# Capsule passes 2 and 3 of a graph network: VectorE's sums and inverses of exponentials, and GpSimd's additions, in another place of their queues

## The chip, the cores and the metric

The kernel runs on one core of one Trainium2 chip. The metric is the device time of one execution in microseconds (us), the median of several runs. TensorE (PE), VectorE (DVE), ScalarE (ACT), GpSimd (POOL) and the DMA queue of SyncE (SP) each work through a queue of their own in order, and wait for each other by semaphores that count finished instructions.

## The reference

Four graph layers follow each other on 6250 nodes with 128 features and 100000 edges sorted by target: two graph convolutions, a capsule layer, a mean layer and an edge layer. The change lies in the capsule layer, of which this is the reference:

```python
xc = _l2norm(x.reshape(num_node, NUM_CAPS, dpc))   # 8 capsules of 16 features
z = xc[src]
u = xc
for _ in range(NITER):                             # 3 passes
    p = jnp.einsum('ecd,ecd->ec', z, u[trg])
    p = jax.nn.softmax(p / TAU, axis=1)            # over the 8 capsules of an edge
    msg = z * p[:, :, None]
    u = jax.ops.segment_sum(msg, trg, num_segments=num_node)
    u = _l2norm(u + xc)
```

## The kernel before

The edges are cut into 196 chunks of 512 (four tiles of 128 edges), the nodes into 49 blocks of 128. Every pass over the edges goes through the same 244 steps; a step is one chunk against one block of target nodes. There are seven passes (CONV1, CONV2, CAPS1, CAPS2, CAPS3, MEAN, EDGE). The change touches CAPS2 and CAPS3 alone, the second and third turn of the loop above.

In these two passes one step goes through all engines. TensorE gathers u for the step's edges by 12 bf16 matrix multiplications (L1025) into one of two PSUM buffers `ps_u`. VectorE multiplies by z (`zu`, L1840; z lies in the buffer `ring`, which SyncE's queue refills from HBM) and sums over the 16 features of a capsule (`logit`, L1851). ScalarE takes the exponential (`prob`, L1325). For two steps together, a pair, VectorE sums the eight exponentials of an edge (`sum_pair`, L1818, 128x64 to 128x8) and inverts the sums in place (`invert_pair`, L1826). GpSimd multiplies the pair's exponentials by the inverses (the shares `prob_n`, L866), then each step's z by its shares (the messages, L532, into four buffers, `msg` 0 to 2 and `before`). TensorE adds a step's messages up per target node with the one-hot matrix of the step (L975, in the buffers `ps_sum` 0 and 1, `ps_a`, `ps_b`), ScalarE copies that sum to SBUF (L1344, into `next_row`, `next_block` and two parts of `iota`), and GpSimd adds it to the node's running sum in `x` (L858).

What runs when is set by the order in which each engine's body function writes its instructions for iteration k. TensorE: u of step k, then the message sum of step k-4. VectorE: `zu` of step k-1; in odd iterations `sum_pair` of steps k-3 and k-2; `logit` of step k-1; in odd iterations `invert_pair`. A pair so begins with an even step and ends with an odd one. ScalarE: exponential of step k-1, the step's one-hot matrix in fp32 (L1329), the issue of a load of one-hot matrices that are needed later, the copy of the sum of step k-4. GpSimd: in even iterations the shares of steps k and k+1, then the message of step k, then the addition of step k-3.

`sum_pair` waits for the exponential of step k-2 (`prob_ready`), whose `logit` VectorE wrote as its last instruction of the iteration before. `zu` waits for u (`u_ready`) and for its chunk of z (`landed`), and has a few register instructions of VectorE's sequencer ahead of it, which compute where the chunk lies. `logit` waits for its own `zu`, `invert_pair` for its own sums.

The steps run partly in loops and partly in written-out rounds of four. In each of the two passes VectorE's and GpSimd's loops do 12 steps a turn, TensorE's and ScalarE's 8. Near the start and the end of a pass VectorE and ScalarE also carry the normalising of the node blocks (`piece_work`: squares, roots, divisions, splitting into bf16 parts), in written-out rounds.

Of the kernel before, what the change touches and what calls it, by code (L numbers as in the profile page):

```python
# [6 lines left out]
P = 128  # L7
# [3 lines left out]
TILES = 4  # L11
# [23 lines left out]
HOTS = 4  # L35
LOADED = 8
CAPS = 8
# [83 lines left out]
def build(nc, x_in, src_in, staged_in, dst_in, dst_rows_in, row_last_in, last_row_in, last_col_in, attr_rows, w1, b1, w2, b2, w_mean, b_mean,  # L121
          w_edge, b_edge, w_out, b_out, gamma, beta, out):
    fp32, bf16, i32, u8 = mybir.dt.float32, mybir.dt.bfloat16, mybir.dt.int32, mybir.dt.uint8
    ALU = mybir.AluOpType
# [5 lines left out]
    with ctx:  # L130
# [41 lines left out]
        prob = sb("prob", [P, HOTS, TILES * CAPS])  # L172
        prob_n = sb("prob_n", [P, HOTS, TILES * CAPS])
        psums = sb("psums", [P, HOTS, TILES])
# [628 lines left out]
        @block.gpsimd  # L803
        def _(pool):
            nc.gpsimd.memset(WE_attr[:, :, :], 0.0).then_inc(consts_ready, 1)
            nc.gpsimd.memset(attr_t[:, :, :], 0.0).then_inc(consts_ready, 1)
            nc.gpsimd.iota(iota[:, :], pattern=[[1, 256]], base=0, channel_multiplier=0,
                           allow_small_or_imprecise_dtypes=True).then_inc(consts_ready, 1)
            nc.gpsimd.iota(node_id[:, :], pattern=[[P, NB]], base=0, channel_multiplier=1,
                           allow_small_or_imprecise_dtypes=True).then_inc(consts_ready, 1)  # L810
            nc.gpsimd.iota(sign_shift, pattern=[[-2 * P, NB]], base=1, channel_multiplier=-2,
                           allow_small_or_imprecise_dtypes=True).then_inc(consts_ready, 1)
            nc.gpsimd.memset(half_rows, DST_ROWS / 2.0).then_inc(consts_ready, 1)
            nc.gpsimd.iota(iota_c[:, :], pattern=[[P, 2]], base=0, channel_multiplier=1,
                           allow_small_or_imprecise_dtypes=True).then_inc(consts_ready, 1)
            nc.gpsimd.memset(ones[:, :], 1.0).then_inc(consts_ready, 1)
            nc.gpsimd.memset(next_row[:, :], 0.0).then_inc(ident_ready, 1)
            nc.gpsimd.memset(next_block[:, :], 0.0).then_inc(ident_ready, 1)
            nc.gpsimd.memset(ident[:, :], 0.0).then_inc(ident_ready, 1)
            nc.gpsimd.memset(ident16[:, :], 0.0).then_inc(ident_ready, 1)  # L820
            pool.wait_ge(ident_ready, 4)
            for m, base in ((ident, 0), (ident16, 0), (next_row, -1), (next_block, P - 1)):

                nc.gpsimd.affine_select(out=m[:, :], in_=m[:, :], compare_op=ALU.not_equal, fill=1.0,
                                        base=base, pattern=[[-1, P]], channel_multiplier=1)\
                  .then_inc(ident_ready, 1)
            for q in range(GROUPS):
                if q in SIGN_GROUPS:
                    pool.wait_ge(sign_rows_found, q // 2 + 1)
                else:  # L830
                    pool.wait_ge(rows_found, q // 2 + 1)
                for b in blocks_in(q):
                    nc.gpsimd.indirect_dma_start(
                        out=near(b), out_offset=None, in_=dst_rows_in,
                        in_offset=bass.IndirectOffsetOnAxis(ap=found_i[:, b:b + 1], axis=0))\
                      .then_inc(near_in[q], 16)
            pool.wait_ge(src_loaded, 16)

            def messages(m, past=None):

                G = STEPS * (CAPS1 + m)

                def body(s, k, chunk, have):
                    if have(0):
                        make(s, k, chunk)
                    if have(3):
                        add(s.back(3), k - 3, chunk(3))

                def add(s, k, chunk):
                    place = block_of(s, chunk) * P  # L850
                    if not s.fixed:
                        place = pool.snap(place)
                    if s.fixed and (s + 0) % PIECE == 0 and s + 0 < PIECES * PIECE:
                        pool.wait_ge(acc_started, PIECES + thirds_before(m, (s + 0) // PIECE + 1))
                    pool.wait_ge(step_added, s + G)
                    pool.wait_ge(sum_out, s + (G + 1))
                    to = x_flat[:, ds(place, P)]
                    nc.gpsimd.tensor_tensor(to, sums_out[k % len(sums_out)], to, ALU.add)\  # L858
                      .then_inc(step_added, 1)

                def make(s, k, chunk):
                    if k % 2 == 0:
                        at = k % HOTS
                        pool.wait_ge(exp_inverted, s + (G + 2))
                        pool.wait_ge(msg_ready, s + (G - 2))
                        nc.gpsimd.tensor_tensor(  # L866
                            prob_n[:, at:at + 2, :].rearrange("p i (t c) -> p (i t) c", c=CAPS),
                            prob[:, at:at + 2, :].rearrange("p i (t c) -> p (i t) c", c=CAPS),
                            psums[:, at:at + 2, :].rearrange("p i t -> p (i t)").unsqueeze(2)
                            .to_broadcast([P, 2 * TILES, CAPS]), ALU.mult).then_inc(share_ready, 2)  # L870
                    if m == 1 and s.fixed and s + 0 < 2:

                        pool.wait_ge(step_summed, s + (G - 1))
                    else:
                        pool.wait_ge(step_summed, s + (G + 1 - len(messages_at)))
                    pool.wait_ge(share_ready, s + (G + 1))
                    message(nc.gpsimd, k % len(messages_at), chunk(0), prob_n[:, k % HOTS, :]).then_inc(msg_ready, 1)
                over_steps(pool, ENGINE.Pool, body, 3, LONG, PIECE_HEAD, behind=past, tail=m == 2)
                return body, 3

            for n, p in enumerate(GATHERS):
                before_this = CHUNKS * p
                slots = SLOTS[p]
                if before_this:
                    pool.wait_ge(slot_free, before_this)
                if p in (CONV1, MEAN):
                    pool.wait_ge(table_stored, 16 * len(CUTS) * (1 if p == CONV1 else 2))
                else:
                    pool.wait_ge(rows_stored, 16 * WINDOWS * (CONV2, CAPS1, EDGE).index(p) + 16 * WINDOWS)
                for c in range(CHUNKS):  # L890
                    if c in STAGED[p]:
                        continue
                    if c >= slots:

                        pool.wait_ge(slot_free, before_this + c + 1 - slots)
                    for t in range(tiles_of(c)):
                        nc.gpsimd.indirect_dma_start(  # L897
                            out=slot(p, c % slots)[:, t * P:(t + 1) * P], out_offset=None, in_=tables[p],
                            in_offset=bass.IndirectOffsetOnAxis(ap=src[:, c * TILES + t:c * TILES + t + 1], axis=0))\
                          .then_inc(rows_in[c % slots], 16)  # L900
                if p == CAPS1:
                    messages(2, messages(1))

            for i, g in enumerate(SCALAR_ENDS):
                pool.wait_ge(out_scaled, i + 1)
                at = slice(g * GROUP, (g + 1) * GROUP)
                nc.gpsimd.tensor_tensor(acc[:, at, :], acc[:, at, :], h[:, at, :], ALU.add).then_inc(out_ready, 1)
# [503 lines left out]
        def _(dve):  # L1411
# [370 lines left out]
            def caps_pass(n, p, past=None):  # L1782
# [5 lines left out]
                def body(s, k, chunk, have):  # L1788
# [41 lines left out]
                        hot(s, k, chunk(0), p)  # L1830
                    if have(far) and p == CAPS1:
                        sum_exps()
                    if have(near):

                        place = ring_at(chunk(near))
                        if not s.fixed:
                            place = dve.snap(place)
                        dve.wait_ge(landed, in_range(chunk(near)) + (1 + CHUNKS * p))
                        dve.wait_ge(u_ready, s + (G + 1 - near))
                        V.tensor_tensor(zu[:, one, :], ps_u[one][:, :],  # L1840
                                        ring_flat[:, ds(place, TILES * P)], ALU.mult)\
                         .then_inc(zu_ready, 1)
                    if whole_pair:
                        sum_pair()
                    if have(far) and p == CAPS1:
                        invert()
                    if have(near):
# [5 lines left out]
                         .then_inc(logit_ready, 1)  # L1853
                    if have(far) and p == CAPS1:
                        share()
                    if whole_pair:
                        invert_pair()
                    if have(lag) and p == CAPS1:
                        add_step(s.back(lag), k - lag, chunk(lag), p, caps_sums[p])
                    if have(far) and p == CAPS1:  # L1860
# [195 lines left out]
```

## Time and profile before

| | |
|---|---|
| median of 3 runs | 8107.24 us (8091.14 to 8114.17) |
| the profiled execution | 8097.29 us, its span 8095.2 us |
| busy share of the span | PE 52%, DVE 47%, ACT 21%, POOL 56% |
| capsule passes 2 and 3 | from 4280 to 5245 us of the span |
| in their loops | DVE 77%, ACT 53%, POOL 85% busy |

The shares of the whole span are means over passes with different limits. In the first two and last two passes GpSimd's indirect gathers and SyncE's queue fill the time (the chain that ended last has SyncE's queue for 10% of the span), and TensorE, VectorE and ScalarE are each busy for half or less; capsule passes 2 and 3 gather nothing from the node tables, and there all engines are close to full. The change is read from that stretch.

### The profile page before, as it was taken

The numbers are of one execution on the slowest core, as the hardware profiler recorded it, in microseconds if no ns is written. First come the engines' busy times: TensorE is split into PE (matmuls) and PEld (weight loads), VectorE is DVE, ScalarE is ACT, GpSimd is POOL, SyncE is SP. The second block draws the span as 40 slices with busy tenths as digits, with TensorE's granted clock in tenths as the row PEclk, the third lists the DMA queues.
The fourth block names the chain that finished last, engine by engine and source line by source line (L and its number), as shares of the span: only waits on it lengthen the run. The fifth ranks groups of instructions, "written<-read, shape, count | busy, mean of one in ns | idle before, by whom it ended". The sixth has DMA issues, their size and how long they took to land. (4 is left out here: it accounts for less than half of the span.)

```text
span 8095.2 us, 136883 instructions
## 1 busy us (share of the span) xinstructions
PE 4172.6 (52%) x27588; PEld 3663.0 (45%) x27589; DVE 3792.1 (47%) x9468; ACT 1659.6 (21%) x4108; POOL 4508.1 (56%) x5150
## 2 busy tenths in 40 slices
PE   0444444344444445555558989734455543555554
PEld 0334343343333334444557888724444442343343
DVE  3222222244444455555568787833333344444445
ACT  2000000011111132222235565501111112111112
POOL 5455555455555545555557888745555545555553
PEclk9665666666566667777779999956666676777777
DMA  3111111111111133333337878611111111111112
GB/s 93 47 51 50 52 52 50 45 50 50 50 50 49 50 100 122 124 123 118 124 128 235 250 229 250 199 51 50 49 51 51 50 48 45 52 52 50 52 51 74
DMA packets 462305, 702.25 MB, mean 87 GB/s; under 512 B 95985, under 2 KB 218110, under 8 KB 461778
## 3 DMA queue, kind: packets, MB, share of 16 engines
q0 software_dynamic: 125680, 259.25, 12.3%
q10 hardware_dynamic: 210816, 255.92, 9.8%
q1 hardware_dynamic: 125538, 184.63, 7.2%
q14 instruction: 242, 1.98, 0.1%
q8 instruction: 29, 0.48, 0.0%
HBM read 506.20 MB, written 189.54 MB: 86 GB/s over the span
## 5 line engine op out<-in xcount | busy, mean ns | idle before, releaser
L897 POOL DMA_INDIRECT u_parts<-table,src x3080 | 2913.3, 946 | 2634.4 <-SPq L684 1647.5
L975 PE MATMUL ps_sum<-u_parts,onehot 128*128 x2928 | 681.3, 407 | 1089.4 <-SPq L745 932.6
L975 PE MATMUL ps_u<-u_parts,onehot 128*128 x2928 | 634.9, 389 | 1096.5 <-SPq L745 822.0
L975 PEld LDWEIGHTS ps_sum<-u_parts,onehot 128*128 128x128 f32 x2928 | 601.0, 304 | 1171.9 <-issue 1171.5
L897 POOL DMA_INDIRECT ring<-table,src x774 | 739.6, 956 | 667.5 <-SPq L684 405.7
L975 PEld LDWEIGHTS ps_u<-u_parts,onehot 128*128 128x128 f32 x2928 | 566.2, 290 | 1152.8 <-issue 1152.6
L1531 DVE SCALAR_TENSOR_TENSOR onehot<-dst,minus_row,beside 128x512 f32<-128x512 f32 x1100 | 817.1, 744 | 332.7 <-issue 290.0
L975 PEld LDWEIGHTS ps_sum<-msg,onehot 128*128 128x128 f32 x4896 | 748.2, 227 | 473.6 <-issue 212.0
L975 PE MATMUL ps_sum<-msg,onehot 128*128 128x128 f32 x4896 | 806.8, 317 | 275.9 <-DVE msg L532 212.5
L1840 DVE TENSOR_TENSOR zu<-ps_u,ring 128x512 f32<-128x512 f32 x732 | 503.2, 687 | 729.4 <-remote 490.4
L1053 PE MATMUL ps_u<-WE_attr,attr_t 128*128 128x512 f32 x488 | 348.6, 804 | 541.7 <-ACT attr_t L1385 417.8
L1094 ACT ACTIVATE wide_t<-ps_a 128x512 f32<-128x512 f32 x244 | 144.3, 591 | 2062.6 <-PE ps_a L934 1234.2
L1025 PE MATMUL ps_u<-u_parts,hots 128*128 x5856 | 508.1, 241 | 109.4 <-issue 61.1
L1851 DVE TENSOR_REDUCE logit<-zu 128x32 f32<-128x512 f32 x732 | 500.5, 684 | 11.1 <-issue 0.2
L1025 PEld LDWEIGHTS ps_u<-u_parts,hots 128*128 128x128 bf16 x5856 | 428.3, 109 | 154.7 <-issue 139.9
L1546 DVE TENSOR_TENSOR acc<-ps_sum,acc 128x128 f32 x488 | 140.3, 288 | 725.8 <-PE ps_sum L975 328.5
L1546 DVE TENSOR_TENSOR acc<-ps_u,acc 128x128 f32 x244 | 70.9, 291 | 788.9 <-PE ps_u L975 438.8
L532 POOL TENSOR_TENSOR msg<-ring,prob_n 128x512 f32<-128x512 f32 x366 | 389.3, 1064 | 56.0 <-POOL prob_n L866 48.7
L1954 DVE TENSOR_TENSOR zu<-ps_u,u_parts 128x512 f32<-128x512 f32 x244 | 168.1, 689 | 498.4 <-SPq L745 204.0
L1053 PEld LDWEIGHTS ps_u<-WE_attr,attr_t 128*128 128x128 f32 x488 | 96.8, 247 | 564.2 <-ACT attr_t L1385 341.3
L934 PE MATMUL ps_a<-ident,wide 128*128 128x128 f32 x976 | 231.2, 383 | 208.9 <-DVE wide L1962 113.2
L1393 ACT ACTIVATE msg<-zu 128x512 f32<-128x512 f32 x244 | 153.1, 627 | 780.1 <-DVE zu L1954 466.1
(224 smaller groups left out, 6659.0 us busy)
## 6 DMA issues: line engine op xcount, KB each, us to landing
ring<-z_rows SPq DMA_DIRECT2D x392, 256.0 KB, 3.7
ring<-table SPq DMA_DIRECT2D x6144, 0.5 KB
hot_rows<-hots ACTq DMA_DIRECT2D x244, 256.0 KB
hots<-hot_rows ACTq DMA_DIRECT2D x244, 256.0 KB, 3.5
z_rows<-ring SPq DMA_DIRECT2D x196, 256.0 KB
u_parts<-table,src POOLq DMA_INDIRECT x3080
table<-hots ACTq DMA_DIRECT2D x122, 256.0 KB
wide<-hot_rows ACTq DMA_DIRECT2D x122, 256.0 KB, 3.5
```

The costliest lines, as they stand in the source:

```text
L532: return eng.tensor_tensor(messages_at[buf].rearrange("p (c d) -> p c d", d=CAP_DIM), ring_flat[:, ds(ring_at(chunk), TILES * P)].rearrang ...
L897: nc.gpsimd.indirect_dma_start(out=slot(p, c % slots)[:, t * P:(t + 1) * P], out_offset=None, in_=tables[p], in_offset=bass.IndirectOffset ...
L934: last = nc.tensor.transpose(ps_a[:, t * P:(t + 1) * P], win_in[:, t, :], ident[:, :])
L975: last = nc.tensor.matmul(sums[k % len(sums)][:, 0:P], lhsT=(onehot[:, k % HOTS, :, :] if hots_of is None else hots_of)[:, t, :], rhs=rows ...
L1025: last = nc.tensor.matmul(ps_u[(k - back) % 2][:, t * P:(t + 1) * P], lhsT=hot_pairs[at][:, 1, t * P:(t + 1) * P], rhs=parts[:, i * P:(i + ...
L1053: nc.tensor.matmul(ps_u[k % 2][:, :], lhsT=attr_t[:, k % 2, :], rhs=WE_attr_flat, start=True, stop=True).then_inc(attr_mm, 1)
L1393: nc.scalar.activation(msg[:, (k - 1) % 2, :], zu[:, (k - 1) % 2, :], ACT.Gelu)\
L1531: V.scalar_tensor_tensor(out=buffers[k % len(buffers)], in0=per_row(dst[:, ds(chunk * TILES, TILES)], [P, TILES, P]), scalar=minus_row0[:, ...
L1546: V.tensor_tensor(to, sums[k % len(sums)][:, 0:P], to, ALU.add)\
L1840: V.tensor_tensor(zu[:, one, :], ps_u[one][:, :], ring_flat[:, ds(place, TILES * P)], ALU.mult)\
L1851: V.tensor_reduce(logit[:, one, :], zu[:, one, :].rearrange("p (c d) -> p c d", d=CAP_DIM), AX, ALU.add)\
L1954: V.tensor_tensor(zu[:, one, :], ps_u[one][:, :], ring_of(EDGE)[:, ds(ring_at(chunk(1), EDGE), TILES * P)], ALU.add)\
```

## The change

In `caps_pass` of VectorE the sums of a pair stand ahead of `zu` in the same iteration instead of behind it, and the inverses stand between `zu` and `logit` instead of behind `logit`. In `messages` of GpSimd the shares get a function of their own, and in even iterations the addition of step k-3 stands between the shares and the first message instead of behind that message. In odd iterations GpSimd's order is as before. No instruction is added, dropped or changed in size.

```diff
@@ GpSimd, messages(m) @@
                 def body(s, k, chunk, have):
+                    if have(0) and k % 2 == 0:
+                        scale_pair(s, k)
+                    if have(3) and k % 2 == 0:
+                        add(s.back(3), k - 3, chunk(3))
                     if have(0):
                         make(s, k, chunk)
-                    if have(3):
+                    if have(3) and k % 2:
                         add(s.back(3), k - 3, chunk(3))
...
@@ VectorE, caps_pass(n, p) @@
+                    if whole_pair:
+                        sum_pair()
                     if have(near):
...
                          .then_inc(zu_ready, 1)
                     if whole_pair:
-                        sum_pair()
+                        invert_pair()
                     if have(far) and p == CAPS1:
                         invert()
...
                     if have(far) and p == CAPS1:
                         share()
-                    if whole_pair:
-                        invert_pair()
```

`scale_pair` is the code that opened `make` in even iterations; it waits for the inverses (`exp_inverted`), and the message behind it for the shares (`share_ready`).

VectorE's queue in the loop of a pass, two steps of before: the first `zu` and `logit` belong to an odd step, the second to the even step behind it (`psums` holds the sums and then the inverses of the pair before that even step; REGISTER_ALU and ISA are the sequencer's own instructions ahead of `zu`).

```order
L1840 TENSOR_TENSOR zu<-ps_u,ring 128x512
L1851 TENSOR_REDUCE logit<-zu 128x32
L1838 REGISTER_ALU x2
L1839 REGISTER_ALU
L1840 ISA
L1840 TENSOR_TENSOR zu<-ps_u,ring 128x512
L1818 TENSOR_REDUCE psums<-prob 128x8
L1851 TENSOR_REDUCE logit<-zu 128x32
L1826 RECIPROCAL psums<-psums 128x8
```

The same place of the changed kernel (lines lie some 7 to 9 further down).

```order
L1849 TENSOR_TENSOR zu<-ps_u,ring 128x512
L1860 TENSOR_REDUCE logit<-zu 128x32
L1825 TENSOR_REDUCE psums<-prob 128x8
L1847 REGISTER_ALU x2
L1848 REGISTER_ALU
L1849 ISA
L1849 TENSOR_TENSOR zu<-ps_u,ring 128x512
L1833 RECIPROCAL psums<-psums 128x8
L1860 TENSOR_REDUCE logit<-zu 128x32
```

The sums moved from behind the even step's `zu` to ahead of its register instructions, and the inverses from behind its `logit` to ahead of it.

GpSimd's queue in the loop, one pair of before (`prob_n` are the shares, `msg` the messages, `x` the running sums).

```order
L866 TENSOR_TENSOR prob_n<-prob,psums 128x64
L876 REGISTER_ALU
L532 ISA
L532 TENSOR_TENSOR msg<-ring,prob_n 128x512
L858 ISA
L858 TENSOR_TENSOR x<-iota,x 128x128
L532 ISA
L532 TENSOR_TENSOR before<-ring,prob_n 128x512
L858 ISA
L858 TENSOR_TENSOR x<-next_row,x 128x128
```

The same place of the changed kernel.

```order
L870 TENSOR_TENSOR prob_n<-prob,psums 128x64
L862 ISA
L862 TENSOR_TENSOR x<-iota,x 128x128
L883 REGISTER_ALU
L532 ISA
L532 TENSOR_TENSOR msg<-ring,prob_n 128x512
L532 ISA
L532 TENSOR_TENSOR before<-ring,prob_n 128x512
L862 ISA
L862 TENSOR_TENSOR x<-next_row,x 128x128
```

The first addition moved from behind the pair's first message to ahead of it; the rest stands as it did.

## Rows read from the trace of the kernel before

**Rows 1.** Busy time by stretch: length, then each engine's (instructions), PEclk, DMA

```profile
4385.23:4702.12 316.89, 290.35 (x3362) 273.88 (x3361) 243.88 (x507) 167.39 (x509) 267.82 (x420) 1.00 0.82 251
4864.49:5181.50 317.01, 290.13 (x3362) 273.89 (x3361) 243.59 (x507) 168.33 (x509) 267.87 (x420) 1.00 0.81 251
4702.12:4864.49 162.37, 137.91 (x1522) 126.39 (x1522) 141.42 (x283) 109.81 (x287) 131.94 (x190) 0.99 0.73 223
```

**Rows 2.** Waits of GpSimd, 4280 to 5245: total us, times, longest

```profile
POOL prob_n L866 <- issue: 82.5, 114, 3.4
POOL msg L532 <- POOL prob_n L866: 48.7, 211, 0.3
```

**Rows 3.** Timeline, GpSimd in the loop: start, us, engine, line, operation [idle before, releaser]

```profile
4555.36 0.30 POOL L866 TENSOR_TENSOR prob_n<-prob,psums 128x64 f32<-128x64 f32 x1
...
4556.89 0.46 POOL L858 TENSOR_TENSOR x<-next_block,x 128x128 f32 x1
4557.31 1.06 POOL L532 TENSOR_TENSOR msg<-ring,prob_n 128x512 f32<-128x512 f32 x1
...
4558.98 0.30 POOL L866 TENSOR_TENSOR prob_n<-prob,psums 128x64 f32<-128x64 f32 x1 [0.20 <-issue]
4559.49 1.06 POOL L532 TENSOR_TENSOR msg<-ring,prob_n 128x512 f32<-128x512 f32 x1 [0.22 <-POOL prob_n L866]
```

**Rows 4.** Timeline, TensorE's weight loads in the loop, the message sum

```profile
4560.60 0.97 PEld L975 LDWEIGHTS ps_a<-msg,onehot 128*128 128x128 f32 x8 [0.34 <-POOL msg L532]
```

**Rows 5.** Timeline, VectorE in the loop, an odd step and the even one

```profile
4555.70 0.69 DVE L1840 TENSOR_TENSOR zu<-ps_u,ring 128x512 f32<-128x512 f32 x1 [0.62 <-PE ps_u L1025]
4556.43 0.69 DVE L1851 TENSOR_REDUCE logit<-zu 128x32 f32<-128x512 f32 x1
4557.32 0.69 DVE L1840 TENSOR_TENSOR zu<-ps_u,ring 128x512 f32<-128x512 f32 x1 [0.20 <-PE ps_u L1025]
4557.93 0.21 DVE L1818 TENSOR_REDUCE psums<-prob 128x8 f32<-128x64 f32 x1
4558.06 0.68 DVE L1851 TENSOR_REDUCE logit<-zu 128x32 f32<-128x512 f32 x1
4558.65 0.19 DVE L1826 RECIPROCAL psums<-psums 128x8 f32<-128x8 f32 x1
```

**Rows 6.** Timeline, VectorE where its loop turns round

```profile
4561.36 0.68 DVE L1851 TENSOR_REDUCE logit<-zu 128x32 f32<-128x512 f32 x1
...
4563.60 0.69 DVE L1840 TENSOR_TENSOR zu<-ps_u,ring 128x512 f32<-128x512 f32 x1 [1.45 <-issue]
4564.41 0.69 DVE L1851 TENSOR_REDUCE logit<-zu 128x32 f32<-128x512 f32 x1
```

**Rows 7.** Timeline, ScalarE in the loop: exponentials and a copied sum

```profile
4544.15 0.22 ACT L1325 ACTIVATE prob<-logit 128x32 f32<-128x32 f32 x1
...
4545.52 0.28 ACT L1344 ACTIVATE next_block<-ps_sum 128x128 f32<-128x128 f32 x1 [0.61 <-ACT onehot L1329]
4545.69 0.22 ACT L1325 ACTIVATE prob<-logit 128x32 f32<-128x32 f32 x1
...
4557.15 0.23 ACT L1325 ACTIVATE prob<-logit 128x32 f32<-128x32 f32 x1 [0.38 <-DVE logit L1851]
```

**Rows 8.** Timeline, VectorE: sums that could not start before the exponential

```profile
4546.00 0.22 DVE L1818 TENSOR_REDUCE psums<-prob 128x8 f32<-128x64 f32 x1
...
4734.05 0.68 DVE L1840 TENSOR_TENSOR zu<-ps_u,ring 128x512 f32<-128x512 f32 x1
4736.20 0.22 DVE L1818 TENSOR_REDUCE psums<-prob 128x8 f32<-128x64 f32 x1 [1.47 <-issue]
```

**Rows 9.** Timeline, VectorE: zu behind a wait of its own, first and last

```profile
4289.39 0.69 DVE L1840 TENSOR_TENSOR zu<-ps_u,ring 128x512 f32<-128x512 f32 x1 [0.43 <-DVE ps_c L1722]
...
5234.36 0.69 DVE L1840 TENSOR_TENSOR zu<-ps_u,ring 128x512 f32<-128x512 f32 x1 [0.43 <-DVE x L1741]
```

**Rows 10.** GpSimd's additions: times, ns least, median, most

```profile
L858 POOL TENSOR_TENSOR x<-iota,x x244: 449/457/1147, 4294.5 to 5244.8; 128x128 f32 x122
```

More of the change, by code:

```diff
@@ L859, in add, with scale_pair @@
                       .then_inc(step_added, 1)
-                def make(s, k, chunk):
[L862 to L870, printed above, removed]
+                def scale_pair(s, k):
+                    at = k % HOTS
+                    pool.wait_ge(exp_inverted, s + (G + 2))
+                    pool.wait_ge(msg_ready, s + (G - 2))
+                    nc.gpsimd.tensor_tensor(
+                        prob_n[:, at:at + 2, :].rearrange("p i (t c) -> p (i t) c", c=CAPS),
+                        prob[:, at:at + 2, :].rearrange("p i (t c) -> p (i t) c", c=CAPS),
+                        psums[:, at:at + 2, :].rearrange("p i t -> p (i t)").unsqueeze(2)
+                        .to_broadcast([P, 2 * TILES, CAPS]), ALU.mult).then_inc(share_ready, 2)
+                def make(s, k, chunk):
                     if m == 1 and s.fixed and s + 0 < 2:
```

## The prediction, made before the changed kernel ran

> **What bounds the kernel now.** I read the slices first: the change touches only the stretch from 4280 to 5245 us, so whatever it does is some per cent of 965 us. Then busy time by stretch. The loops of the two passes take 316.89 and 317.01 us [rows 1]; GpSimd runs five instructions a pair, so its 420 are 84 pairs in each, 3.773 us a pair. The other 76 of the 244 pairs lie in written-out rounds, half of them around the border of the passes (190 instructions, 38 pairs in 162.4 us, 4.27 us each) [rows 1]. TensorE's clock stands at its upper level, 2.4 GHz, in the loops [rows 1]. No engine is full there: GpSimd 85%, VectorE 77%, TensorE's weight loads 86%. So a chain of waits sets the pace, and the waits say which. GpSimd loses 82.5 us ahead of the shares and 48.7 us between shares and first message [rows 2]. The profile names nothing for the 82.5 us ("issue"), but the timelines do: the inverse at 4558.65 lasts 0.19 us, and 0.14 us behind its end the shares start [rows 3, 5]. GpSimd waits for inverses, and TensorE for the message behind them (0.34 us, [rows 4]). The inverse is late because VectorE does the even step's `zu` and `logit` around it: `zu` 4557.32, sums 4557.93, `logit` 4558.06, inverse 4558.65 [rows 5], while the exponential that the sums need had started at 4557.15 and taken 0.23 us [rows 7].
>
> **The inverses come earlier.** Exponential to sums takes 0.31 us where nothing else holds the sums (4545.69 to 4546.00, [rows 7, 8]), so here they could start at 4557.46. If `zu` followed them by as little as `logit` does now (0.13 us, [rows 5]), it would start at 4557.59, and the inverse, 0.61 us behind it as the sums are now, at 4558.20: 0.45 us earlier.
>
> **GpSimd's addition** costs nothing by its length: it fills the 0.22 us in which the message waits for its shares [rows 3]. Shares to first message is 0.51 us now (4558.98 to 4559.49); with the addition between it is 0.26 + 0.42 = 0.68 (0.30 less the 0.04 by which neighbours overlap; 4556.89 to 4557.31) [rows 3]. So the first message is 0.17 us later behind its shares, the second one 0.25 us earlier (0.68 + 1.02 against 0.51 + 1.02 + 0.42). The addition itself waits for nothing new: it needs the copied sum of step k-3, and ScalarE copies that ahead of the exponential of step k+1, without which the shares cannot start. What queues behind it is the message, and behind that TensorE's sum. If the registers ahead of the addition are not covered, it is up to 0.2 us more.
>
> **VectorE's new place to wait.** The sums now stand directly behind the odd step's `logit`, and need the exponential of that very `logit`. Today `zu` of the even step covers this trip to ScalarE and back; afterwards nothing does, and `zu`, `logit`, the next odd step and TensorE's use of `ps_u` queue behind the wait. This closes a circle through VectorE and ScalarE, whose length no earlier inverse can shorten. From the even step's `zu` on:
> - `zu` to `logit`: 0.73 us (4555.70 to 4556.43) [rows 5];
> - `logit` to its exponential: 0.72 us (4556.43 to 4557.15) [rows 5, 7];
> - that exponential to the odd step's: at least 1.54 us (4544.15 to 4545.69), because a one-hot matrix, the issue of a load and a copied sum lie between on ScalarE [rows 7]; VectorE's own way to it is shorter;
> - exponential to sums: 0.31 us [rows 7, 8];
> - sums to the next even `zu`: not in the trace. The lower end is 0.13 us, as sums to `logit` [rows 5]; the upper end 0.43 us: where VectorE has waited for its own last result and the register instructions ahead of `zu` then run uncovered, `zu` starts 0.42 to 0.43 us behind that result, twelve times in the stretch, the first and last in [rows 9]. Afterwards exactly this stands there: a wait, the short sums (0.21 us), the registers, `zu`. I take 0.37 us, near the upper end, because the 0.43 holds some 0.09 us of wake-up that the 0.31 has already, and the sums go ahead.
>
> The sum is 0.73 + 0.72 + 1.54 + 0.31 + 0.37 = 3.67 us a pair. Once in six pairs VectorE's loop turns round between an even `logit` and the odd `zu`: 2.24 us there (4561.36 to 4563.60), 0.81 to `logit` [rows 6], then 0.72 + 0.31 + 0.37, and 0.73 ahead of it: 5.18 us. The mean over six pairs is (5 x 3.67 + 5.18) / 6 = 3.92 us, against 3.77 now; with 0.13 us it is 3.68, with 0.43 us 3.98. For 168 pairs that is +25 us (-15 to +35). This is a floor: what disturbs it from outside (TensorE's and GpSimd's loop turns, a late chunk) adds to it, as today's 3.77 lies above its own chain. I add 0.02 us a pair, 3 us. What covered the trip so far is the even `zu` of 0.69 us; GpSimd's gain goes into its own idle time.
>
> **The written-out rounds.** Where node blocks are normalised, a piece of that work behind the odd `logit` mostly covers the trip, and the pace there (4.27 us a pair, VectorE 87% busy [rows 1]) is not set by inverses. But where ScalarE comes late, VectorE's `zu` now runs inside the wait: at 4734.05 `zu`, then 1.47 us idle until the sums at 4736.20 [rows 8]. Ten times the sums of these pairs wait like that; each will have the 0.7 us of `zu` behind the wait instead of in it: +7 us at most, more if registers follow. Against it stand earlier inverses, by up to 0.7 us, on pairs that are seldom bound by them: at most 0.2 us x 76 = -15 us. I take +5 us (-15 to +15).
>
> GpSimd's additions last 449 ns at least, 457 in the median and 1147 at most [rows 10]; the long ones lie in this stretch, and 14 of those that move ahead of a first message are longer by 0.48 us, which then delays that message: bounds 0 to +7 us, and I take none of it, as TensorE waits there for other things too. The Trainium skill has a rule on who slows whom (SBUF — State Buffer, Who interferes with whom): a VectorE instruction with two SBUF inputs contends with a GpSimd instruction that reads SBUF. By it the whole 7 us would be paid; the sums and inverses, of one SBUF input, would do nothing to GpSimd.
>
> **Sum.** +25 + 3 + 5 = +33 us on the profiled execution's 8097.3 us: 8130. The median of the runs shown is 10 us higher, 8107.2, which gives 8140. I name **8136 us**; 0.3% (24 us) is about what a measurement of this kernel can tell from no change.
>
> **Rivals.**
> *The wait is nearly free.* The sequencer works the registers off behind the short sums, and `zu` follows in 0.13 us. The circle is then 3.68 us and gains 0.09 us a pair: -15 us, with the rounds -15 to 0: 8085 to 8105. For it: back-to-back instructions of VectorE follow without a gap [rows 5]. Against it: twelve places where they did not [rows 9]. The Trainium skill says of a semaphore between VectorE instructions that it costs nothing extra (VectorE: DVE Perf Modes, The DRAIN you can't avoid); by that sentence this rival would hold. Rows 9 show 0.43 us behind a wait where register instructions follow.
> *Faster, by the chain through GpSimd.* If VectorE's stop stays covered by its waits for TensorE (0.62 and 0.20 us, [rows 5]) and ScalarE keeps up, what counts is the inverse 0.45 us earlier less the message 0.17 later: 0.28 us on a chain that comes back every second pair (a message is summed behind u of four steps later), 0.14 x 244 = -34 us: 8065 to 8075. It decides from a circle of VectorE and ScalarE below 3.4 us; above that it cannot. The 1.54 us on ScalarE speak against it.
> *Slower still.* The wait for the exponential falls on `zu` where TensorE needs the buffer at once, so that TensorE's stalls and the circle add up instead of covering each other: 0.4 us a pair instead of 0.15, +65 us or more: 8165 to 8190.
> *It moves nothing.* Both effects stay in idle time: 8097 to 8107.
>
> **Chances.** Forecast 0.62 (slower 0.55, within 0.3% 0.07); wait nearly free 0.18 (within 0.16, faster 0.02); faster by GpSimd's chain 0.07; slower still 0.08; nothing 0.05. So slower by over 0.3% 0.63, within 0.28, faster 0.09. The range 8085 to 8168 takes in the forecast with both ends of sums to `zu`, the rounds' bounds, and the nearly free wait; it leaves out most of the two outer rivals.
>
> **What would show it.** Right: the loops' pairs lengthen to 3.9 us; GpSimd's wait between shares and message is gone but its wait ahead of the shares stays or grows; VectorE has a new idle time ahead of the sums (0.3 us or more, on ScalarE's exponential) and 0.15 to 0.2 us ahead of the even `zu`; its waits for u shrink. Wrong: sums to `zu` of 0.13 us, or pairs of the loop at 3.7 us or less, or exponentials that follow each other in under 1.5 us in the loop.

## The result, and the profile after

The changed kernel takes **8176.44 us** (median of 9 runs, 8161.86 to 8192.35) against 8107.06 (10 runs, 8091.14 to 8114.17): a ratio of 1.0088, 95% interval 1.0076 to 1.0100. The forecast was 8136 us, with a range up to 8168. So the direction held and the size did not: 69 us more in the median, where 29 were forecast (33 on the profiled execution).

The profiled execution took 8170.64 us (span 8168.8), 73.4 more than before. Here is the busy time of the whole stretch from GpSimd's first shares of CAPS2 to the last of CAPS3, in the kernel before and then in the changed one (columns as in rows 1):

```profile
4280.28:5239.67 959.39, 852.44 (x9690) 797.82 (x9691) 765.41 (x1578) 544.41 (x1561) 792.88 (x1212) 0.99 0.77 238
```

```profile
4297.60:5326.48 1028.88, 874.01 (x9690) 804.35 (x9691) 790.79 (x1579) 550.63 (x1561) 794.44 (x1212) 0.99 0.72 222
```

The stretch grew by 69.5 us; the other 3.9 lie in passes that the change does not touch. From here on this length, first shares to last, is called the span of the two passes. The profiled executions of all kernels in this document differ by up to 95 us in their other passes (7136 to 7231 us), which no kernel here changes, so the spans are the better measure of what a change does. Each kernel has one profiled execution, so how well a span repeats was not measured, and differences of a few microseconds between spans are not certain. The same pairs as in rows 1, in the changed kernel (loop, loop, border):

```profile
4409.35:4750.29 340.94, 298.68 (x3357) 275.08 (x3358) 248.59 (x507) 169.33 (x507) 267.78 (x420) 1.00 0.76 232
4924.29:5263.95 339.66, 298.66 (x3358) 275.63 (x3359) 248.56 (x507) 169.35 (x507) 267.78 (x420) 1.00 0.75 233
4750.29:4924.29 174.00, 140.09 (x1526) 128.32 (x1524) 149.73 (x283) 111.55 (x285) 132.96 (x190) 0.98 0.70 210
```

Against 316.89, 317.01 and 162.37 us [rows 1] that is +24.1, +22.6 and +11.6; the pairs ahead of the first loop and behind the second bring the other 11.2. So **46.7 us were lost in the loops** (84 pairs each, 4.05 us a pair instead of 3.77) **and 22.8 in the 76 pairs of the other windows.** TensorE's clock stood at its upper level, 2.4 GHz, in the loops before and after.

Where the engines wait in these passes: first VectorE's view of waits (total us, times, longest), then GpSimd's.

```profile
DVE psums L1825 <- ACT prob L1332: 125.0, 198, 3.0
DVE zu L1849 <- issue: 61.6, 203, 1.5
DVE zu L1849 <- PE ps_u L1032: 17.0, 14, 1.4
```

```profile
POOL prob_n L870 <- ACT next_row L1351: 102.5, 92, 2.5
...
POOL msg L532 <- POOL prob_n L870: 1.1, 4, 0.3
```

VectorE has a new wait, ahead of the sums, 198 times and 125 us; its waits for u are nearly gone (17.0 us, 100.1 before). GpSimd no longer waits between shares and first message (1.1 us instead of 48.7, [rows 2]), and waits all the more ahead of the shares: 257.9 us under all the names that the profile gives this wait, 136.9 before. The profile names a copied sum of ScalarE as the releaser, but what ends last is the inverse: in the quiet pair below it ends at 4546.98, and the shares start 0.14 us later, at 4547.12, as in the kernel before. VectorE's timeline of one quiet pair and of a turn-round, which answers to rows 5 and 6:

```profile
4543.18 0.69 DVE L1860 TENSOR_REDUCE logit<-zu 128x32 f32<-128x512 f32 x1
4543.79 0.68 DVE L1849 TENSOR_TENSOR zu<-ps_u,ring 128x512 f32<-128x512 f32 x1
4544.50 0.69 DVE L1860 TENSOR_REDUCE logit<-zu 128x32 f32<-128x512 f32 x1
4545.75 0.22 DVE L1825 TENSOR_REDUCE psums<-prob 128x8 f32<-128x64 f32 x1 [0.56 <-ACT prob L1332]
4546.18 0.69 DVE L1849 TENSOR_TENSOR zu<-ps_u,ring 128x512 f32<-128x512 f32 x1 [0.21 <-issue]
4546.78 0.20 DVE L1833 RECIPROCAL psums<-psums 128x8 f32<-128x8 f32 x1
4546.90 0.69 DVE L1860 TENSOR_REDUCE logit<-zu 128x32 f32<-128x512 f32 x1
...
4549.48 0.22 DVE L1825 TENSOR_REDUCE psums<-prob 128x8 f32<-128x64 f32 x1 [0.58 <-ACT prob L1332]
...
4550.64 0.69 DVE L1860 TENSOR_REDUCE logit<-zu 128x32 f32<-128x512 f32 x1
4552.69 0.69 DVE L1849 TENSOR_TENSOR zu<-ps_u,ring 128x512 f32<-128x512 f32 x1 [1.37 <-issue]
4553.51 0.69 DVE L1860 TENSOR_REDUCE logit<-zu 128x32 f32<-128x512 f32 x1
4554.73 0.22 DVE L1825 TENSOR_REDUCE psums<-prob 128x8 f32<-128x64 f32 x1 [0.53 <-ACT prob L1332]
```

And ScalarE's, which answers to rows 7: the exponentials of that quiet pair (even, odd), and those of a pair between which ScalarE's own loop turns.

```profile
4543.90 0.23 ACT L1332 ACTIVATE prob<-logit 128x32 f32<-128x32 f32 x1 [0.48 <-DVE logit L1860]
...
4545.26 0.28 ACT L1351 ACTIVATE iota<-ps_b 128x128 f32<-128x128 f32 x1 [0.61 <-ACT onehot L1336]
4545.44 0.22 ACT L1332 ACTIVATE prob<-logit 128x32 f32<-128x32 f32 x1
...
4568.04 0.23 ACT L1332 ACTIVATE prob<-logit 128x32 f32<-128x32 f32 x1 [0.56 <-DVE logit L1860]
...
4569.89 0.23 ACT L1332 ACTIVATE prob<-logit 128x32 f32<-128x32 f32 x1 [0.21 <-issue]
```

The circle can be walked: even `logit` 4543.18, its exponential 4543.90 (0.72), the odd one 4545.44 (1.54), sums 4545.75 (0.31), even `zu` 4546.18 (0.43), even `logit` 4546.90 (0.72): 3.72 us, the very time from logit to logit. With ScalarE's turn the step of 1.54 is 1.85.

### The profile page after: what moved, and what is told of

The parts are those of the page before. It is cut to its first block and busy times, and to the rows that moved or that the text cites. A ratio compares the mean times of both kernels' runs of the same rounds, so it can differ in the third digit from the quotient of the medians.

```text
span 8168.8 us, 136891 instructions
## 1 busy us (share of the span) xinstructions
PE 4196.7 (51%) x27588; PEld 3669.7 (45%) x27589; DVE 3817.3 (47%) x9468; ACT 1667.2 (20%) x4108; POOL 4499.9 (55%) x5150
```

## Experiments

Ratios are to the kernel before, run on the same chip as the experiment (its median was 8163 to 8178 us there), and the spans of the two passes are compared with 959.39 (before) and 1028.88 us (changed).

**Which half of the change?** First VectorE's part alone, which is the changed kernel less its edit of GpSimd's `messages`:

```diff
-                    if have(0) and k % 2 == 0:
-                        scale_pair(s, k)
-                    if have(3) and k % 2 == 0:
-                        add(s.back(3), k - 3, chunk(3))
                     if have(0):
                         make(s, k, chunk)
-                    if have(3) and k % 2:
+                    if have(3):
                         add(s.back(3), k - 3, chunk(3))
```

Then GpSimd's part alone, less the edit of VectorE's `caps_pass`:

```diff
-                    if whole_pair:
-                        sum_pair()
                     if have(near):
...
                     if whole_pair:
-                        invert_pair()
+                        sum_pair()
...
+                    if whole_pair:
+                        invert_pair()
```

> VectorE's new order alone; GpSimd's instructions stand as in the kernel before. Theory (a circle through VectorE and ScalarE sets the pace: zu, logit, exponential, sums, zu): GpSimd's part has nothing to do with the loss, so the loops keep 4.05 to 4.08 us a pair and the time stays at 8165 to 8182 us. Rival (GpSimd's addition, which puts the first message 0.17 us later behind its shares, is a good part of the loss through TensorE): at least 0.12 us a pair come back, 8130 to 8155 us.

> GpSimd's addition between shares and first message alone; VectorE as in the kernel before. Theory: VectorE does not wait ahead of its sums, so nothing of the circle is there; the first message comes 0.17 us later behind its shares and the second 0.25 us earlier, 8095 to 8125 us, within 0.3% of the kernel before. Rival (GpSimd's part is a good part of the loss): 8130 us or more.

Measured: 1.0082 (1.0061 to 1.0103) and 1.0007 (0.9996 to 1.0017). Busy time of the span and of the first loop, VectorE's part alone, then GpSimd's:

```profile
4328.86:5354.24 1025.38, 875.17 (x9693) 801.38 (x9693) 783.55 (x1579) 549.96 (x1561) 795.38 (x1213) 0.99 0.73 222
4439.32:4779.88 340.56, 298.45 (x3360) 275.42 (x3361) 248.49 (x507) 169.10 (x507) 268.85 (x421) 1.00 0.76 232
```

```profile
4325.10:5284.71 959.61, 842.34 (x9687) 795.51 (x9688) 766.65 (x1578) 542.22 (x1560) 788.87 (x1212) 0.99 0.77 238
4431.11:4746.60 315.49, 288.36 (x3362) 273.20 (x3361) 243.22 (x507) 166.85 (x509) 267.43 (x421) 1.00 0.81 252
```

VectorE's order alone brings 66.0 of the 69.5 us; GpSimd's alone moves the span by 0.2 us. The rival of the later message falls.

**Loops and rounds apart.** The changed order in the loops only; where a step is written out, both engines keep the order of before.

```diff
-                    if have(3) and k % 2 == 0:
+                    if have(3) and k % 2 == 0 and not s.fixed:
...
-                    if whole_pair:
+                    if whole_pair and not s.fixed:
                         sum_pair()
```

(and the old places of the sums, the inverse and the addition where `s.fixed`).

> The changed kernel's order in the loops alone; in the written-out rounds VectorE and GpSimd keep the order of the kernel before. Theory (two losses that have nothing to do with each other: some 0.28 us on each of 168 loop pairs, and some 20 us in the written-out rounds, where zu used to run while VectorE waited for a late exponential): the loops stay at 4.06 us a pair, and the rounds return to the time of before: from the first shares to the last 1002 to 1010 us (changed 1028.9, before 959.4), a ratio to before of 1.0055 to 1.0065. Rival (the loops' loss runs on into the rounds beside them, all of one cause): the span stays above 1020 us.

Measured: 1.0057 (1.0038 to 1.0076), a span of 1006.88 us, and in the first loop still 4.03 us a pair:

```profile
4330.21:5337.09 1006.88, 869.12 (x9683) 802.33 (x9681) 776.75 (x1578) 546.06 (x1560) 791.89 (x1213) 0.99 0.74 226
4435.83:4774.77 338.94, 297.93 (x3356) 274.83 (x3357) 248.72 (x508) 168.83 (x509) 267.78 (x421) 1.00 0.76 234
```

The two losses are separate: 22.0 us belong to the rounds (1028.88 less 1006.88), 47.5 to the loops.

**Is sums to `zu` a term of the circle?** VectorE works off the registers of the even step, and its two waits, ahead of the sums.

```diff
-                    if whole_pair:
-                        sum_pair()
                     if have(near):
                         place = ring_at(chunk(near))
...
                         dve.wait_ge(u_ready, s + (G + 1 - near))
+                        if whole_pair:
+                            sum_pair()
                         V.tensor_tensor(zu[:, one, :], ps_u[one][:, :],
```

(where a pass ends and there is no `zu`, the sums stand as before.)

> The changed kernel, but VectorE works off the even step's registers (place in the ring, two waits) ahead of the sums instead of behind them. Theory: sums to zu is a term of the circle; it falls from 0.43 us to 0.13 to 0.2 us, each of the 168 loop pairs gets shorter by as much (0.23 to 0.30 us), the written-out rounds a little too: 8120 to 8140 us. Rival (TensorE's stalls and the circle add up, or TensorE or GpSimd sets the pace): what the registers give back turns into a wait elsewhere and no more than 10 us come back, 8165 to 8180 us.

Measured: 1.0038 (1.0022 to 1.0053), a span of 995.81 us, 33 less than the changed kernel. The exponential, and on VectorE the sums and `zu`:

```profile
4547.88 0.22 ACT L1332 ACTIVATE prob<-logit 128x32 f32<-128x32 f32 x1
```

```profile
4548.30 0.22 DVE L1825 TENSOR_REDUCE psums<-prob 128x8 f32<-128x64 f32 x1 [0.69 <-SPq L678]
4548.47 0.69 DVE L1851 TENSOR_TENSOR zu<-ps_u,ring 128x512 f32<-128x512 f32 x1
```

Sums to `zu` fell from 0.43 to 0.17 us, as the theory had it, but exponential to sums rose from 0.31 to 0.42: the net is 0.15 us a pair, and the loops gave back about that (4.05 to 3.89 us a pair). (The releaser in the sums' row is one of `zu`'s waits, which now stand in front of the sums.) What leaves the circle comes off the time; it does not turn into another wait. The ratio lies in the theory's range of 8120 to 8140 us, scaled (1.0016 to 1.0041), though a pair gained 0.15 us and not 0.23.

**Is ScalarE's way from the even to the odd exponential a term?** The two loads that ScalarE issues in a pair are put together, behind a copied sum (`next_load` is the code that stood behind the one-hot matrix).

```diff
+                    if k % 2 and have(2):
+                        next_load(s.back(1), k - 1)
+                    if k % 2 and have(1):
+                        next_load(s, k)
```

> The changed kernel, but ScalarE issues the two loads of a pair behind the odd step's copied sum, not one behind each one-hot matrix. Theory: the way from the even exponential to the odd one is a term of the circle; without the load between it falls from 1.54 to 1.61 us to 1.3 to 1.4 us (then VectorE's own 1.32 us from logit to logit counts), and a loop pair from 3.72 to about 3.5 us: 20 to 40 us less than the changed kernel, a ratio to before of 1.004 to 1.0065. If both loads don't fit ahead of the next even exponential, they hold that one, and nothing is gained. Rival (the pace is set by TensorE and GpSimd; ScalarE only follows): 1.0075 to 1.009.

Measured: 1.0076 (1.0057 to 1.0095), a span of 1022.55 us. This run didn't test what it was made for: in odd iterations k ScalarE works on step k-1, the even one, so the loads stood in the wrong half of the pair, between the two exponentials (4544.17 and 4545.72, the two issues between them):

```profile
4544.17 0.23 ACT L1344 ACTIVATE prob<-logit 128x32 f32<-128x32 f32 x1 [0.87 <-DVE logit L1867]
...
4544.70 0.34 ACTq L1282 DMA_DIRECT2D hots<-hot_rows  x1
...
4545.22 0.34 ACTq L1282 DMA_DIRECT2D hots<-hot_rows  x1
4545.72 0.23 ACT L1344 ACTIVATE prob<-logit 128x32 f32<-128x32 f32 x1 [0.64 <-DVE logit L1867]
```

The spacing is still 1.55 us here, and little came back, 6.3 us. Put right, with `k % 2 == 0` in both lines:

> The changed kernel, but ScalarE issues the two loads of a pair behind the copied sum that follows the odd step's exponential, so that no load stands between the even exponential and the odd one. Theory: that spacing falls from 1.54 to 1.61 us to about 1.3 to 1.35 us (VectorE's 1.32 us from logit to logit then counts), and the quiet loop pair from 3.72 to about 3.45 us, if the two loads fit ahead of the next even exponential; from the first shares to the last 30 to 45 us less than the changed kernel's 1028.9 us, a ratio to before of 1.0035 to 1.0055. Rival (the pace is set elsewhere): a span above 1020 us, 1.0075 or more.

Measured: 1.0029 (1.0017 to 1.0042), a span of 985.27 us, 43.6 less than the changed kernel. ScalarE's exponentials of a pair:

```profile
4543.29 0.23 ACT L1344 ACTIVATE prob<-logit 128x32 f32<-128x32 f32 x1 [0.90 <-DVE logit L1867]
...
4544.48 0.23 ACT L1344 ACTIVATE prob<-logit 128x32 f32<-128x32 f32 x1 [0.28 <-DVE logit L1867]
```

The spacing is 1.19 us, less than VectorE's 1.32 from logit to logit, because the even exponential is now a little late behind the two loads (0.85 us after its logit instead of 0.72). The quiet pair takes 3.51 us, and the pairs of 4.04 us where ScalarE's loop turns are gone. The circle through VectorE and ScalarE is shown; a pace set by TensorE or GpSimd would not have followed. The ratio came out 0.06% below the range that the theory gave.

**VectorE's turn-round.** 24 steps in a turn instead of 12:

```diff
-                over_steps(dve, ENGINE.DVE, body, lag, LOADED if p == CAPS1 else LONG, ...
+                over_steps(dve, ENGINE.DVE, body, lag, LOADED if p == CAPS1 else 2 * LONG, ...
```

> The changed kernel with 24 steps instead of 12 in a turn of VectorE's loops in these two passes: 14 turn-rounds less. Theory: each turn-round adds 1.5 us to its pair in the circle (5.2 against 3.72 us), so 14 of them give 21 us back: a ratio to before of 1.0055 to 1.007. Rival (the turn-round is hidden beside the stalls of other engines, whose own loops turn too): less than 8 us, 1.0075 or more.

Measured: 1.0078 (1.0062 to 1.0093), a span of 1020.33 us, 8.6 less. By its ratio the run went to the rival, but its timeline shows that the rival's reason is not it:

```profile
4452.56 0.69 DVE L1860 TENSOR_REDUCE logit<-zu 128x32 f32<-128x512 f32 x1
4455.44 0.69 DVE L1849 TENSOR_TENSOR zu<-ps_u,ring 128x512 f32<-128x512 f32 x1 [2.20 <-issue]
```

This turn of 24 steps is the longest: the median of the twelve in the two loops idles 2.12 us, that of the 24 turns of 12 steps in the changed kernel 1.38. Two short turns less a long one are 0.64 us, twelve times: 7.7 us. Just that came back in the loops (680.6 to 672.9 us), and 8.6 in the span. The turn counts in full; it is the saving that I had sized as if a turn cost the same whatever its length.

**The cover restored.** Sums behind the even `zu` again, the inverse directly behind them and ahead of the logit, GpSimd as changed.

```diff
-                    if whole_pair:
-                        sum_pair()
                     if have(near):
...
                     if whole_pair:
+                        sum_pair()
                         invert_pair()
```

> The changed kernel with the pair's sums put back behind the even zu, and the inverse directly behind them, ahead of the logit; GpSimd's part as changed. Theory: zu covers the trip to ScalarE again, the wait ahead of the sums falls below 0.1 us in the loops, and the loops return to 3.8 us a pair or less; the inverse stays ahead of the logit, so the shares come earlier than before: 8065 to 8107 us. Rival (the earlier inverse or GpSimd's addition itself costs the time): 8130 us or more.

Measured: 0.9990 (0.9979 to 1.0002), a span of 947.74 us. In the first loop, VectorE's waits for the exponential, and the busy times:

```profile
DVE psums L1825 <- ACT prob L1332: 0.2, 1, 0.2
```

```profile
4428.69:4733.16 304.47, 287.93 (x3364) 273.11 (x3363) 247.02 (x507) 167.35 (x508) 267.69 (x421) 1.00 0.84 261
```

One wait instead of 83, and 3.62 us a pair: 0.14 to 0.15 less than before. The loops gain 24 us on before, and the rest of the span loses 12 (337.9 us against 325.5). GpSimd's part alone lost 2.6 us there (328.1), so most of it comes with VectorE's order; why it costs time in the written-out rounds was not tried. So the next version uses it in the loops alone and leaves the rounds as before; a second run of it turns VectorE's loops every 24 steps, and a third keeps GpSimd's queue as in the kernel before. VectorE's part, against the kernel before:

```diff
                     if whole_pair:
                         sum_pair()
+                        if not s.fixed:
+                            invert_pair()
...
-                    if whole_pair:
+                    if whole_pair and s.fixed:
                         invert_pair()
```

> In the loops the sums behind the even zu, the inverse directly behind them, ahead of the logit, and GpSimd's addition ahead of the first message; in the written-out rounds all as in the kernel before. Theory: the loops' 3.63 us a pair of the earlier run with this order stays, and the rounds take the time of before: 168 x 0.147 us = 25 us less than before from the first shares to the last (932 to 938 us), a ratio of 0.9965 to 0.998. Rival (the gain in the loops is given back where the rounds take over): 0.999 or more.

> The order that was faster than before (in the loops sums behind zu, inverse behind the sums, GpSimd's addition ahead of the first message; rounds as before), with 24 steps in a turn of VectorE's loops. Two turn-rounds of 12 steps cost 2 x 1.37 us of idle time in the changed kernel, one of 24 steps 2.20 us: if the turn lies on the path here as it did there, 14 x 0.54 = 7.6 us less than with 12 steps, a ratio to before of 0.996 to 0.9975. Rival (GpSimd, which is nearly full here, or TensorE takes the pace): no less than with 12 steps, 0.9975 to 0.9985.

> The kernel before with one edit: in the loops the inverse stands directly behind the sums (behind the even zu), ahead of the logit; GpSimd's queue as before. It tells the two halves of the faster version apart. Theory (the chain through GpSimd runs over the inverse, and an inverse that is 0.3 to 0.4 us earlier shortens it; GpSimd's addition ahead of the first message gave only 0.02 us a pair alone): most of the 22 us comes from this half, 936 to 945 us from the first shares to the last, a ratio to before of 0.997 to 0.9985. Rival (only both together gain, since with the old order the shares still wait ahead of the first message): above 950 us, 0.999 or more.

Measured: **0.9976** (0.9967 to 0.9985), 0.9976 (0.9966 to 0.9986) and 0.9982 (0.9970 to 0.9994). The three spans, in this order:

```profile
4330.15:5267.75 937.60, 849.28 (x9687) 800.15 (x9688) 775.76 (x1578) 541.88 (x1560) 790.55 (x1212) 0.99 0.78 243
```

```profile
4333.85:5273.67 939.82, 852.28 (x9687) 798.81 (x9688) 775.55 (x1578) 545.93 (x1560) 791.86 (x1212) 0.99 0.78 242
```

```profile
4343.58:5285.47 941.89, 852.59 (x9689) 800.56 (x9690) 775.75 (x1578) 542.54 (x1560) 789.85 (x1213) 0.99 0.78 242
```

The first is faster than before, by 0.24%, and than the changed kernel: 21.8 us off the span of before. Longer turns add nothing to it, as its rival said: where the sums are covered, VectorE's turn is not what sets the pace. Of the 21.8 us, 17.5 come from the earlier inverse alone. GpSimd's addition brings 4.3 more in the spans; the intervals of the two ratios overlap, so that part is small and not certain. (In the two loops alone the inverse brings 13.9 us and the addition 8.1 more.)

## Why the prediction was right and wrong

**What bounds the kernel** held: a chain through GpSimd's inverses before. It is shown from the other side: with the inverse earlier and the sums still covered, the pair falls to 3.62 us. That is the *rival of the faster chain*; its condition, that VectorE's stop stays covered, was what the change broke. That its 0.14 us a pair comes close is luck: its working counts half of what the inverse gains and takes the addition's delay off. In the last run the inverse alone stood 0.53 us nearer to its exponential (1.00 us behind it in the loops' mean instead of 1.53), which gives 0.27 by that working, and 0.08 came; and GpSimd's addition gave 0.05 on top instead of costing. "No engine is full" left out TensorE's matrix multiplications, 290.35 of the loop's 316.89 us [rows 1], the busiest of all; they still do not set the pace, as the loop falls to 304.47 us. And not all engines are close to full, as the text ahead of the prediction has it: the circle runs through ScalarE, which is busy for half of the loops.

**The new circle** held as a mechanism: 0.72, 1.54 and 0.31 us came as written in a quiet pair. Its turn-round came out at 5.17 to 5.25 us (forecast 5.18) by errors that cancel: from `logit` to `zu` 2.05 us instead of 2.24 (4550.64 to 4552.69), from `logit` to sums 1.22 instead of 1.03 (4553.51 to 4554.73), and sums to `zu` 0.42 to 0.43 instead of 0.37. The signs named beforehand came too: a new idle time ahead of the sums on ScalarE's exponential, 0.2 us ahead of the even `zu`, and no wait between shares and first message (0.70 us from 4547.12 to 4547.82 on GpSimd, forecast 0.68). What failed are the sizes of three terms.

**"I take 0.37 us" for sums to `zu`** is the first step that failed: it is 0.43 us in 89 of 168 loop pairs, 0.42 in 52, and 0.433 in the mean, some 11 us for the 168 pairs. The upper end of the bounds was right. The reason for going below it was not: the 0.43 us do not hold the 0.09 us of wake-up that the 0.31 has already. The sums start 0.09 us behind the end of the exponential (4545.66 to 4545.75), and `zu` the full 0.43 us behind the sums. The Trainium skill's sentence that a semaphore between VectorE instructions costs nothing extra (VectorE: DVE Perf Modes, The DRAIN you can't avoid), measured there on copies in a row, would have given the rival of the nearly free wait. The trace agrees with it only where no register instruction stands between (0.17 us, less than the sums' own 0.22); with them it is 0.43.

**"I add 0.02 us a pair" for what disturbs the circle from outside** is the second. Twelve pairs, six for each turn of VectorE's loop, take 48.92 us in the changed kernel:

```profile
4542.03 0.22 DVE L1825 TENSOR_REDUCE psums<-prob 128x8 f32<-128x64 f32 x1 [0.64 <-ACT prob L1332]
...
4590.95 0.22 DVE L1825 TENSOR_REDUCE psums<-prob 128x8 f32<-128x64 f32 x1 [0.64 <-ACT prob L1332]
```

The circle as forecast gives 10 x 3.67 + 2 x 5.18 = 47.06. Of the 1.86 us between, sums to `zu` are 0.78 in the ten pairs without a turn (eight times 0.05 to 0.06, and twice 0.16, one pair behind each turn), ScalarE's loop turn 0.62 (twice 1.85 instead of 1.54 us; the third turn of the twelve pairs falls together with VectorE's), and 0.28 a spacing of up to 1.62 instead of 1.54; most of the rest is `zu` to `logit` behind a turn (0.82 us instead of 0.73). I had 0.24 for ScalarE's turn and the spacing together. ScalarE's turn lies *in* the circle; I had looked at TensorE's and GpSimd's turns, which lie beside it. The loops lost 46.7 us where 28 were forecast.

**"+7 us at most" in the written-out rounds**, of which I took +5, is the third, and as large as the first two together: +22.8 us. I counted the ten sums that wait in the kernel before (9.4 us), though the change itself makes more of them wait: 35 in the changed kernel, 26.2 us, as in the loops, where 166 of 168 wait and one did before. And a late one can cost more than the 0.7 us of a `zu`. Here is the place that answers to 4734.05 in rows 8, where ScalarE loads tables; ScalarE, then VectorE:

```profile
4786.05 1.28 ACT L1332 ACT_TABLE_LOAD   x1
4787.34 0.23 ACT L1332 ACTIVATE prob<-logit 128x32 f32<-128x32 f32 x1
```

```profile
4784.78 0.68 DVE L1743 TENSOR_TENSOR u_parts<-x,u_parts 128x512 bf16<-128x512 f32 x1
4787.66 0.22 DVE L1825 TENSOR_REDUCE psums<-prob 128x8 f32<-128x64 f32 x1 [2.20 <-issue]
4788.06 0.69 DVE L1849 TENSOR_TENSOR zu<-ps_u,ring 128x512 f32<-128x512 f32 x1 [0.19 <-issue]
4788.67 0.19 DVE L1833 RECIPROCAL psums<-psums 128x8 f32<-128x8 f32 x1
4788.79 0.69 DVE L1860 TENSOR_REDUCE logit<-zu 128x32 f32<-128x512 f32 x1
```

The table is loaded until 4787.33; VectorE idles 2.20 us instead of 1.47, and its even `logit` then stands 1.13 us behind the sums, where before it followed them at once (0.14 us, 4736.20 to 4736.34). That the late sums make up the whole 22.8 us is argued from such places, not shown by a run of its own; that the loss belongs to the order in the rounds is shown (22.0 us). Earlier inverses, for which I allowed -15 us, could give little: in the rounds the inverse stands 1.43 us behind the odd exponential in the mean, against 1.61 before.

**GpSimd's contention** was taken at 0, and costs close to that: its part alone moves the span by 0.2 us. Its addition into `x` from `iota` lasts 456 ns in the median against 457 [rows 10], which says nothing of the long ones: 21 additions last 0.9 us or more before, and 21 in the changed kernel. Here is one of them, on GpSimd, and what VectorE does beside it:

```profile
4365.44 0.96 POOL L862 TENSOR_TENSOR x<-next_block,x 128x128 f32 x1
```

```profile
4365.41 0.68 DVE L1743 TENSOR_TENSOR u_parts<-x,u_parts 128x512 bf16<-128x512 f32 x1
```

All 42 overlap a VectorE instruction that reads two of `x`, `u_parts` and `acc`, which all lie in SBUF. With that the trace agrees with the Trainium skill's rule on two SBUF inputs (SBUF — State Buffer, Who interferes with whom). But only three of the 21 stand behind shares in the changed kernel, where they hold a first message: 1.5 us in all, not the 7 that I had as a bound for 14.

**The rival "slower still"** named the time that came (8165 to 8190), by a mechanism that did not act, so its number is luck: VectorE's waits for u did not add to the circle but fell from 100.1 to 17.0 us, and what was taken out of the circle came off the time.

## What to carry to other kernels

An instruction that waits for another engine should stand behind work that does not need the answer; moving it ahead of that work to make its result earlier closes a circle through both engines, and the circle's length, register instructions and both engines' loop turns included, can become the pace, as it did here. When you cost such a wait, walk the whole circle through both engines at every place of the loops' common period, and count the waits that the new order will have, not those that the old trace shows. Here the same aim, an earlier inverse, paid when the sums stayed covered and only the inverse behind them moved: 0.08 us a loop pair by itself, 0.13 to 0.15 with GpSimd's addition ahead of the first message.

## What the runs showed of the hardware that I had not expected

- A turn of VectorE's loop idled longer with more steps in it: 1.38 us with 12, 2.12 with 24 (medians of 24 and of 12 turns), so doubling the steps saved 0.64 us in 24 of them, not a whole turn.
- Register instructions ahead of a waiting instruction weren't free either: moved ahead of the sums, together with `zu`'s two waits, they shortened sums to `zu` by 0.26 us (0.43 to 0.17) and lengthened exponential to sums by 0.11 (0.31 to 0.42).
- A load issued on ScalarE between a one-hot matrix and the copy behind it held the copy for 0.61 to 0.69 us in the loops of the changed kernel, though the issue itself is shown with 0.34; with the loads elsewhere (the last run on loads, 4543.95) the copy follows without a gap where TensorE's sum is there.
